# A four-layer graph network on one core: one-hot targets of a relational loop made by ScalarE, its factors kept in PSUM, clearings and layernorm moved to other stages

### What does this kernel compute?

```python
h = relu(layernorm(x)); x = x + gcn(h, src, dst, edge_weight)
h = relu(layernorm(x)); x = x + hyperbolic(h, edge_weight1, edge_index, node_vec1)
h = relu(layernorm(x)); x = x + gat3(h, edge_index)      # three attention layers of 8 heads
h = relu(layernorm(x)); x = x + relational2(h, edge_index, edge_type)  # two layers, 65 relations
```

```python
seg = dst * r + edge_type
agg = segment_sum(x[src], seg).reshape(n, r, d)
cnt = segment_sum(ones, seg).reshape(n, r, 1)
out = einsum('nrd,rdk->nk', agg / maximum(cnt, 1.0), W_r) + x @ W_root + b
```

### What was edited?

What it does, by stage:

- `begin` is gone. In `prepare`, ACT issues x's loads on its own queue at the start, then x's store; DVE and ACT make the layernorm ahead of the row casts, in buffers that are free then, and its last step overwrites x (after the store). gcn_in reads x's buffer instead of `g.node`.
- Clears: 0 to 7 in `prepare`, 8 to 12 in `tile_order`, 13 to 21 in gcn_in, 22 to 47 in `bucket_places`.
- `counts` is cleared half by DVE, half by ACT (a copy with scale 0).
- At the end of `edges_ordered` max and reciprocal go; SP stores the plain counts and nobody waits until `after_gcn`, on a semaphore that outlives the stage. In the first relational loop the picked value is a count, so DVE takes max and reciprocal of 128x8 per chunk (`at_least`, `invert`).
- `columns_to_nodes`: DVE copies the even groups, ACT the odd.
- Hyperbolic loop: ACT's wait for the weights stands ahead of `keep_h` of chunk 0, no longer ahead of everything; its sums are cleared by POOL in the projection before. The three attention loops' sums likewise.
- First relational loop: `memberT` is made by ACT as distance and relu; `inv` lies in PSUM, beside `iota` in one bank.

```diff
@@ -320,16 +325,23 @@
-                sp.wait_ge(padded, 7)
-                full, rest = N // P, N % P
-                sp.dma_start(g.x_all[:, 0:full, :], g.x[0:full * P, :].rearrange("(t p) d -> p t d", p=P)).then_inc(x_in, 16)
-                sp.dma_start(g.x_all[0:rest, full, :], g.x[full * P:N, :]).then_inc(x_in, 16)
...
+            @block.scalar
+            def _(act):
+                full, rest = N // P, N % P
+                act.dma_start(x[:, 0:full, :], g.x[0:full * P, :].rearrange("(t p) d -> p t d", p=P)).then_inc(x_in, 16)
+                act.wait_ge(padded, 6)
+                act.dma_start(x[0:rest, full, :], g.x[full * P:N, :]).then_inc(x_in, 16)
+                nc.scalar.preload_act_table_set("natural_log_exp_and_others")
+                act.wait_ge(x_in, 32)
+                act.dma_start(g.xs[:, :, :], x[:, :, :]).then_inc(x_out, 16)
+                layernorm_act(nc, act, g, h, sq, stat, asked, given)
@@ -341,6 +353,9 @@
+                dve.wait_ge(x_in, 32)
+                lanes = [Lane(dve, s) for s in lane_s]
+                layernorm_relu(nc, dve, g, lanes, x, h, sq, stat, asked, given, out=x, stored=x_out)
@@ -446,6 +461,7 @@
+                clear_buckets(nc, g, pool, 8, 13)
@@ -708,7 +698,16 @@
+        nodes_in = g.node[:, :, 0:D] if source is None else source
...
+            if clears or zeroed is not None:
+                @block.gpsimd
+                def _(pool):
+                    if zeroed is not None:
+                        nc.gpsimd.memset(zeroed, 0.0)
+                    if clears:
+                        clear_buckets(nc, g, pool, *clears)
@@ -921,7 +920,7 @@
-                clear_buckets(nc, g, pool, 18, CLEARS)
+                clear_buckets(nc, g, pool, 22, CLEARS)
@@ -1103,7 +1102,9 @@
-                act.wait_ge(cleared, 3)
+                nc.scalar.activation(counts[:, NR // 2:NR], g.iota[0:R, 0:1].broadcast_to([R, NR // 2]), ACT.Copy, scale=0.0
+                                     ).then_inc(halved, 1)
+                act.wait_ge(cleared, 2)
@@ -1127,10 +1128,11 @@
-                v.memset(counts[:, :], 0.0).then_inc(cleared, 1)
...
+                v.memset(counts[:, 0:NR // 2], 0.0).then_inc(cleared, 1)
...
+                dve.wait_ge(halved, 1)
@@ -1264,17 +1266,9 @@
-            @block.vector
-            def _(dve):
-                chain = Chain(dve, inverted)
-                chain(nc.vector.tensor_scalar(g.node[:, :, 0:R], g.node[:, :, 0:R], 1.0, None, ALU.max))
-                chain(nc.vector.reciprocal(g.node[:, :, 0:R], g.node[:, :, 0:R]))
...
-                sp.wait_ge(inverted, 2)
-                sp.dma_start(nodes_view(g.inv_count, slice(0, R)), g.node[:, :, 0:R]).then_inc(kept, 16)
-                sp.wait_ge(kept, 48)
+                sp.dma_start(nodes_view(g.counted, slice(0, R)), g.node[:, :, 0:R]).then_inc(g.counts_kept, 16)
@@ -1444,6 +1438,7 @@
+                dve.wait_ge(g.counts_kept, 16)
@@ -1641,10 +1636,13 @@
-                act.wait_ge(w_in, 16 * loads)
-                act.wait_ge(cleared, 6)
-                nc.scalar.activation(b3[:, 1:2], b3[:, 0:1], ACT.Copy, scale=0.5).then_inc(halved, 1)
-                act.wait_ge(halved, 1)
...
+                def weights_ready(c, q, i):
+                    if isinstance(c, int) and c == 0:
+                        act.wait_ge(w_in, 16 * loads)
+                        act.wait_ge(cleared, 5)
+                        nc.scalar.activation(b3[:, 1:2], b3[:, 0:1], ACT.Copy, scale=0.5).then_inc(halved, 1)
+                        act.wait_ge(halved, 1)
@@ -1702,7 +1700,7 @@
-                             (keep_h, 3), (distance, 3), (last_log, 3)], BCHUNKS)
+                             (weights_ready, 3), (keep_h, 3), (distance, 3), (last_log, 3)], BCHUNKS)
@@ -1938,10 +1940,15 @@
-                for t in range(NT // G):
+                for t in range(0, NT // G, 2):
...
-                    nc.vector.tensor_copy(g.node[:, t * G:(t + 1) * G, 0:rows],
-                                          ps[t % 2][:, 0:G * rows].rearrange("p (j r) -> p j r", j=G)).then_inc(copied, 1)
+                    nc.vector.tensor_copy(*node_rows(t)).then_inc(copied[0], 1)
...
+            @block.scalar
+            def _(act):
+                for t in range(1, NT // G, 2):
+                    act.wait_ge(turned, t + 1)
+                    nc.scalar.activation(*node_rows(t), ACT.Copy).then_inc(copied[1], 1)
@@ -2229,11 +2235,9 @@
-                v.memset(sums[:, :], 0.0).then_inc(cleared, 1)
...
-                dve.wait_ge(cleared, 3)
+                dve.wait_ge(cleared, 2)
@@ -2653,18 +2657,19 @@
-        inv = ph.sb("inv", [P, 2, K])
...
-        iota = ph.ps("ps_iota", [P, 512])[:, 0:P]
+        ps_own = ph.ps("ps_own", [P, 512])
+        iota, inv = ps_own[:, 0:P], ps_own[:, P:P + 2 * K].rearrange("p (s k) -> p s k", s=2)
...
-            made, copied, folded, kept = ph.sems("made copied folded kept")
+            made, copied, folded, kept, apart = ph.sems("made copied folded kept apart")
+            dist = ph.sb("dist", [P, CE], BF16)
@@ -2748,6 +2753,18 @@
+                def distances(c, q, i):
+                    act.wait_ge(rel_in[q], 16 * (i + 1))
+                    act.wait_ge(turned, free1(c))
+                    alone(act, mark_a)
+                    nc.scalar.activation(dist[:, :], relrow[:, q, :], ACT.Abs, scale=-1.0, bias=g.lane[:, 0:1]).then_inc(apart, 1)
...
+                def turned_ones(c, q, i):
+                    act.wait_ge(apart, ready(c))
+                    act.wait_ge(inverse, free2(c))
+                    nc.scalar.activation(memberT[:, q % 2].rearrange("p k e -> p (k e)"), dist[:, :], ACT.Relu, scale=-1.0,
+                                         bias=1.0).then_inc(turned, 1)
@@ -2782,7 +2799,9 @@
-                    slotted(act, [(fields, 4), (activate, None, LAG), (keep, None, LAG + 1),
+                    act.sem_inc(turned, START)
+                    act.sem_inc(apart, START)
+                    slotted(act, [(fields, 4), (distances, 3), (turned_ones, 3), (activate, None, LAG), (keep, None, LAG + 1),
@@ -2812,15 +2831,8 @@
-                def turned_ones(c, q, i):
...
-                    dve.wait_ge(rel_in[q], 16 * (i + 1))
-                    dve.wait_ge(inverse, free2(c))
-                    v.tensor_scalar(memberT[:, q % 2].rearrange("p k e -> p (k e)"), relrow[:, q, :], g.lane[:, 0:1],
-                                    None, ALU.is_equal).then_inc(turned, 1)
...
-                    dve.wait_ge(step_a, c * 4 + 1)
+                    dve.wait_ge(step_a, c * 6 + 1)
@@ -2829,17 +2841,25 @@
+                def at_least(c, q, i):
+                    dve.wait_ge(step_a, c * 6 + 4)
+                    v.tensor_scalar(inv[:, q % 2, :], inv[:, q % 2, :], 1.0, None, ALU.max).then_inc(step_a, 1)
...
+                def invert(c, q, i):
+                    dve.wait_ge(step_a, c * 6 + 5)
+                    v.reciprocal(inv[:, q % 2, :], inv[:, q % 2, :]).then_inc(step_a, 1)
...
+                    dve.wait_ge(step_a, c * 6 + 6)
@@ -2875,8 +2895,8 @@
-                                 (choose, 2), (add(3), 0), (take, 2), (add(4), 0), (zero_ones, 3), (turned_ones, 3),
-                                 (add(5), 0), (keep, 2), (add(6), 0), (add(7), 0)])
+                                 (choose, 2), (add(3), 0), (take, 2), (add(4), 0), (zero_ones, 3), (at_least, 2),
+                                 (invert, 2), (add(5), 0), (keep, 2), (add(6), 0), (add(7), 0)])
@@ -3013,8 +3034,8 @@
-                begin(nc, g)
-            project(nc, g, "gcn_in", w["L0_gnn_kernel"], split=g.gcn_table16, split_cols=slice(0, D))
+                project(nc, g, "gcn_in", w["L0_gnn_kernel"], split=g.gcn_table16, split_cols=slice(0, D), source=g.x_all,
+                        clears=(13, 22))
@@ -3027,7 +3048,7 @@
-                    split_cols=slice(0, D), kept=(g.hyp_kept, slice(2 * D, 3 * D)))
+                    split_cols=slice(0, D), kept=(g.hyp_kept, slice(2 * D, 3 * D)), zeroed=g.sums[:, :, :])
```

80 lines of the change are left out of this document (34 added, 46 removed).

### What did one profiled run look like?

One profiled execution on the slowest core, in us unless ns is written; L12 is line 12 of the kernel. 1 busy time (PEld: TensorE's weight loads), 2 busy tenths in 40 slices (PEclk: granted clock), 3 DMA queues, 4 the chain that ended last, 5 costly groups with the idle time before them and its releaser, 6 DMA issues. The chain is left out here.

```text
span 17585.5 us, 349788 instructions
## 1 busy us (share of the span) xinstructions
PE 11994.9 (68%) x77017; PEld 8962.3 (51%) x77018; DVE 12564.2 (71%) x30598; ACT 7334.8 (42%) x19046; POOL 11497.2 (65%) x11851
## 2 busy tenths in 40 slices
PE   4433338599997577776777767777687888844444
PEld 2222215366665466665666656666455555533333
DVE  7877769777777788887888878888765555534443
ACT  1111119555555466664666646666441222200000
POOL 2777750277775477774777747777407777767777
PEclk7555555677777555555665556655696787755555
DMA  6333334333335222222222222222395556621111
GB/s 227 96 94 94 94 79 123 105 103 102 103 103 93 70 58 58 58 58 64 58 59 58 58 65 58 58 58 58 108 413 137 177 175 175 174 60 26 26 26 32
DMA packets 1327025, 1689.35 MB, mean 96 GB/s; under 512 B 834959, under 2 KB 903311, under 8 KB 1293140
## 3 DMA queue, kind: packets, MB, share of 16 engines
q1 hardware_dynamic: 900151, 882.05, 17.2%
q0 software_dynamic: 412640, 597.16, 15.5%
q10 hardware_dynamic: 14112, 208.74, 3.1%
HBM read 1072.24 MB, written 618.81 MB: 96 GB/s over the span
## 5 line engine op out<-in xcount | busy, mean ns | idle before, releaser
L2160 POOL DMA_INDIRECT gat_from_src<-gat_src_dram,gat_src_at x4992 | 4818.5, 965 | 2122.4 <-issue 1520.4
L1635 POOL DMA_INDIRECT all_node<-hyp_dst_dram,hyp_src_at x1768 | 1716.5, 971 | 1380.7 <-ACT hyp_src_at L1653 853.2
L2909 PE MATMUL rel_ps_sum<-all_node,rel_msg 128*64 128x128 f32 x6656 | 1402.9, 381 | 1535.6 <-DVEq L2868 1506.9
L2731 POOL DMA_INDIRECT rel_from_src<-typed_dram,rel_src_at x1664 | 1691.5, 1017 | 1025.6 <-ACT rel_src_at L2746 526.3
L2383 PE MATMUL gat_ps_sum<-all_node,gat_msg 128*80 128x128 f32 x9984 | 2264.8, 420 | 42.4 <-DVE gat_msg L2277 8.1
L2909 PEld LDWEIGHTS rel_ps_sum<-all_node,rel_msg 128*64 128x64 f32 x6656 | 1121.0, 197 | 2033.7 <-DVEq L2868 1341.3
L2383 PEld LDWEIGHTS gat_ps_sum<-all_node,gat_msg 128*80 128x80 f32 x9984 | 2056.7, 251 | 102.6 <-issue 42.4
L1095 POOL DMA_INDIRECT bucket_dram<-all_node,order_index x1664 | 1611.6, 969 | 531.4 <-issue 506.8
L2731 POOL DMA_INDIRECT rel_from_src<-typed_next_dram,rel_src_at x1664 | 1585.0, 953 | 558.2 <-issue 493.0
L2325 DVE TENSOR_TENSOR gat_sums<-gat_sums,gat_ps_sum 80x128 f32 x4992 | 1391.3, 279 | 381.5 <-DVE gat_sums L2325 212.6
L2287 DVE TENSOR_TENSOR_SCAN gat_ps_log<-gat_masks,gat_top,gat_ps_log 8x1024 f32<-8x1024 bf16 x624 | 1461.8, 2343 | 225.2 <-DVE gat_sums L2325 216.6
(11 more groups left out here) (536 smaller groups left out, 26887.7 us busy)
## 6 DMA issues: line engine op xcount, KB each, us to landing
typed_dram<-typed_res SPq DMA_DIRECT2D x98, 2080.0 KB
typed_next_dram<-rel_res ACTq DMA_DIRECT2D x98, 2080.0 KB
gat_relrow<-in_rows_dram SPq DMA_DIRECT2D x624, 256.0 KB
all_node<-gcn_table_dram SPq DMA_DIRECT2D x1664, 48.0 KB
gat_from_src<-gat_src_dram,gat_src_at POOLq DMA_INDIRECT x4992
bucket_dram<-by_dst_zero POOLq DMA_DIRECT2D x48, 1326.0 KB, 6.4
gsum_rec<-bucket_dram SPq DMA_DIRECT2D x221, 288.0 KB, 2.7
all_node<-lo_rows_dram SPq DMA_DIRECT2D x221, 256.0 KB
```

Source lines behind the costliest of these rows:

```text
L1635: nc.gpsimd.indirect_dma_start(from_dst[:, q, k, :], None, g.hyp_dst[:, :], bass.IndirectOffsetOnAxis(ap=src_at[:, q, k:k + 1], axis=0)).t ...
L2160: nc.gpsimd.indirect_dma_start(from_src[:, q, k, :], None, g.gat_src[:, :], bass.IndirectOffsetOnAxis(ap=src_at[:, q, k:k + 1], axis=0)).t ...
L2731: nc.gpsimd.indirect_dma_start(from_src[:, q, k, :], None, table[:, :], bass.IndirectOffsetOnAxis(ap=src_at[:, q, k:k + 1], axis=0)).then_ ...
L2909: last = nc.tensor.matmul(ps_sum[0:D, k, :], msg[:, q % 2, k, :], member[:, q, k, :], start=True, stop=True)
```

### What were the times without the change?

| | |
|---|---|
| median of 3 runs | 17611.45 us (17606.42 to 17614.69) |
| the profiled execution | 17587.28 us, its span 17585.5 us |
| busy over the span | PE 68%, DVE 71%, ACT 42%, POOL 65% |
| mean granted clock of TensorE | 0.62 of full |

### Faster or slower?

New time over old: 0.986, so faster.

The changed kernel takes 17365.8 us (median of 4 runs, 17363.2 to 17379.4) against 17611.7 us before: a ratio of 0.986, 95% interval 0.9845 to 0.9879, some 246 us less. Forecast were 17384 us and a range of 17325 to 17460. The profiled span went from 17585.5 to 17362.0 us, 223.5 less, where the sum of the terms said 227. The two measures differ because the profiled execution of before was faster than each of its timed runs, 24 us under their median, while that of the changed kernel (17363.7) is 2 us under its own. I had carried those 24 us over.

A forecast was written before the change was run, and what follows sets the result against it. Stages run one behind another; POOL's gathers, some stretched beside DVE work, were taken to bound the first relational loop. Terms summed to -227 us, giving 17384 us from the median 17611.4, range 17325 to 17460.

The forecast's parts named there:

- First relational loop: POOL's gathers, stretched beside DVE's target one-hots and message product, return to usual length: -100 us, bounds -107 and -50.
- The inference of the Trainium skill: First relational loop: a two-SBUF-input tensor_tensor doesn't hinder descriptor writing, so only the comparison L2819 counts: 85 us at most.
- 0.30 gap everywhere: First relational loop: plain issue gap of 0.30 us behind each gather, cited against the consumers-bind rival (17434, chance 0.15).
- Start: Stage begin goes (-44), row casts come 17 us late, rows land just under layernorm's end: net -26 us, bounds -10, -33.
- Clears: Moved clears: +10 us in the projection (bounds 0, +20), -10 us in the bucket stage (bounds -6, -12).
- Counts: Ahead of the ordering loop: clearing the counts is split between DVE and ACT, -5 us, bounds 0 and -5.
- End of the ordering: Max and reciprocal go, 44.3 us; counts' store overlaps the sums stage, whose loads queue behind it: -50 us, bounds -44, -89.
- The rival that the loads don't queue: Sums stage: first loads not held up behind the counts' store on SP's queue; 39 us more go, 17345; chance 0.09.
- Hyperbolic loop: ACT's weight wait moves later: gathers start 21 us earlier, consumers gain about 11: -14 us, bounds -10 and -21.
- Attention: Three attention loops: the 10.72 us memset at each start moves to idle POOL in the projection before: -32 us, bounds -25, -32.
- Turning: Turning sums to nodes: copies alternate between DVE and ACT, each bank still waits for its copy: 0, bounds -5 and +5.
- The offset: Whole kernel: the median of runs is 24 us above the profiled execution's 17587.3, so 17384 was forecast instead of 17360.

### Why was the prediction right?

**First relational loop: right, for mostly the right reason.** -104 for -100. The stretched gathers were the cost, shown by the runs with the comparison back (92 us longer), with it out of the fast mode (951 ns) and with the factor in SBUF (28 us longer). The two kinds are not equal, as the first two rows seemed to say: in the trace of before 180 of its 250 long gathers overlap the comparison (67.6 us) and 70 begin inside the product (31.7 us). The inference of the Trainium skill that the prediction weighs (SBUF — State Buffer, SBUF: two separate sides) counted the comparison alone, for 85 us; the run that moves only the comparison has a loop 80 us under that of before. Its number is near because the product's share is a third, and its step is wrong all the same: the product does stretch gathers. What I passed over is how little room the consumers had. "0.30 gap everywhere" said only that POOL was the later one, not by how much; the idle time of DVE's product, 1.1 us per chunk, says it. And 0.74 against 2.2 us is one DVE instruction against two of ACT; one against one it is 0.74 against 1.15.

**Start: right,** with one detail wrong: the rows land with the layernorm's end, not under it, so with these loads moving the layernorm elsewhere would give nothing more. No run undoes this move either.

**Clears: right in sign,** +14.5 for +10 and -11.2 for -10; nine clears in 66 us of projection cost more than the share that they take from the stores, and the run with two clears there gives it back.

**Counts: -0.7 for -5.** POOL's first scatter did come 6.7 us earlier after the stage's start; scatters of 973 instead of 969 ns took 6.7 us. In the later runs the loop takes 2144.6 to 2147.3 us, 4 to 6 less than before, so the term stands and the noise of the scatters is as large as it.

**End of the ordering: right,** -53.5 for -50, and the reason, order on SP's queue, is shown by the store on another queue. The rival that the loads don't queue is refuted; of the 39 us that it would have given, 13 come with the store on the other queue and 23 when it is spread, because the rest is the store's own DMA work.

**Hyperbolic loop: the number right by luck, the step wrong.** I had -14 between an earlier start of 21 us and consumers that gain only 11. The first gather did come 22 us earlier, but no consumer held POOL: its idle time behind the first gather is 538 us before (1380.7 - 842.25) and 538 after (603.5 - 65.2). What took 8 us back is longer gathers, 975 ns for 971, by this row of the page of before and the one above:

```profile
L1635 POOL DMA_INDIRECT all_node<-hyp_dst_dram,hyp_src_at x1768 | 1716.5, 971 | 1380.7 <-ACT hyp_src_at L1653 853.2
```

Half of these 8 us are long gathers, 192 for 171 of 1768, by 34.7 for 30.4 us, most of them beginning beside two-input DVE steps (L1807, L1815, L1820); the other half is that every other gather of this profile is 2.4 ns longer, which the changed kernel run again does not show. The run with ACT's wait back has 978 ns, so the earlier start is not their cause. Why more gathers fall into those steps is open.

**Attention: right,** 12.2, 6.4 and 12.1 us for 10.7 each; no run undoes this move, the first steps in the timeline are what shows it. **Turning: right,** 0.3 us.

**The sum** is better than its terms: clears, counts and the second relational loop came out 4 to 5 us worse than forecast, the first loop, the end of the ordering and the stretch between the relational loops 4 us better each. That 227 meets 223.5 is in part luck.

**The offset** of 24 us between the profiled run and the median was the largest error: without it the forecast would have been 17360.

### What carries over to other kernels?

Where one line takes longer in one loop than in another with the same shapes, look for what runs beside it and at which moment it begins, over all its instances and not two of them; here 64 ns on one instruction were 104 us of the kernel. Ask of a reference loop, too, whether it has the same effect in it. Before speeding up the engine that sets the pace, read how long its consumer still waits for it, per turn: that is all that can be won without helping the consumer too, and a DVE step that frees POOL but lengthens DVE's own turn lost everything again. Work taken off a path often leaves its store behind on the queue; spread such a store over a stage that leaves the DMA engines free.
